# The four turns of an attention step behind the twelve products of its projection

## The edit

In every step but those of the first block, the twelve products of the projection run one after another and the signal that they are done comes behind the twelfth. The turn of the 128x512 tile, which stood behind the sixth product, now stands behind the twelfth; the wait for VectorE's copy of the turned probabilities stands between projection and turn, as before between its first half and the turn.

```diff
                 if part and not first:
-                    project(*part, range(KT // 2))
+                    project(*part, range(KT)).then_inc(done, 1)
                 if behind:
                     wait(pe, probT_dve, n + 1)
                 if g == 0 and has(s - 1):
...
                 if g == 3 and has(a):
                     wait(pe, k_rot, a + 1)
                     turned(qk[:, 1, :]).then_inc(kT_mm, 1)
-                if part:
-                    project(*part, range(KT) if first else range(KT // 2, KT), first).then_inc(done, 1)
+                if part and first:
+                    project(*part, range(KT), first).then_inc(done, 1)
                 if behind:
                     values(n)
```

## What the kernel has to compute

```python
qkv = hidden_states @ Wqkv
q, k, v = jnp.split(qkv, 3, axis=-1)
q = rope(rmsnorm(q, q_norm_w).reshape(b, s, NH, HD), cos, sin)
k = rope(rmsnorm(k, k_norm_w).reshape(b, s, NH, HD), cos, sin)
v = v.reshape(b, s, NH, HD)
scores = jnp.einsum('bqhd,bkhd->bhqk', q, k) * scale
scores = jnp.where(mask[None, None, :, :], scores, jnp.float32(-jnp.inf))
probs = jax.nn.softmax(scores, axis=-1)
o = jnp.einsum('bhqk,bkhd->bqhd', probs, v).reshape(b, s, h)
x = _layernorm(x + o @ Wo, axis=-1)
```

## The kernel as it stood

| | us |
|---|---|
| median of 3 runs | 1138.63 (1137.46 to 1139.06) |
| profiled execution, its time / its span | 1138.86 / 1137.0 |
| PE busy, whole span | 1074.6 (95%) |
| stretch 200 to 300 us (attention): PE / DVE / ACT / POOL busy | 98.33 / 79.43 / 64.23 / 78.19 |
| granted clock in that stretch | 1.00 |

### Profiler output for the unedited kernel

The page is one execution under the profiler, slowest core; times in us unless marked ns, Lnnn a source line. Parts: engine busy times, 40 slices in busy tenths (PEclk is TensorE's granted clock), DMA queues, the critical chain, the costliest instruction groups (busy, mean ns, idle before and its releaser), DMA issues.

```text
span 1137.0 us, 19461 instructions
## 1 busy us (share of the span) xinstructions
PE 1074.6 (95%) x7063; PEld 853.6 (75%) x7063; DVE 707.5 (62%) x1100; ACT 560.8 (49%) x1191; POOL 387.2 (34%) x529
## 2 busy tenths in 40 slices
PE   4899999999999869999899999999999999999995
PEld 3677777777777649888777777777777888888884
DVE  4887778777777741574455555556554575465465
ACT  4566666666666631332366656656653343343330
POOL 4677886787777610000011110111102221011012
PEclk8999999999999965998999999999999999999998
DMA  6111112111120014232789999999987384175132
GB/s 196 50 30 30 31 30 53 37 30 31 30 58 22 20 54 131 84 94 74 256 303 361 361 345 351 362 360 362 363 272 231 113 248 122 47 237 164 54 111 74
DMA packets 123710, 175.78 MB, mean 155 GB/s; under 512 B 10624, under 2 KB 64256, under 8 KB 123616
## 3 DMA queue, kind: packets, MB, share of 16 engines
q1 hardware_dynamic: 117936, 155.92, 42.1%
q0 software_dynamic: 5680, 18.62, 5.1%
HBM read 155.90 MB, written 18.61 MB: 153 GB/s over the span
## 4 chain that ended last, share of the span: by engine, by line
PE 55%; DVE 4%; DMA 1%; issue 1%; ACT 1%; SPq 0%; POOLq 0%; POOL 0%; DVEq 0%; ACTq 0%
PE down_ps L1362 9%; PE gate_ps L1302 3%; PE gate_ps L1303 3%; PE gate_ps L1304 3%; PE up_ps L1304 3%; PE up_ps L1303 3%; PE up_ps L1302 3%; PE down_ps L1318 3%; PE down_ps L1320 3%; PE down_ps L1319 3%; PE gate_ps L1343 3%; PE up_ps L1261 2%; PE gate_ps L1344 2%; PE gate_ps L1345 2%; PE up_ps L1343 2%; PE up_ps L1345 2%
## 5 line engine op out<-in xcount | busy, mean ns | idle before, releaser
L874 POOL DMA_INDIRECT rows<-x_dram,token_i x39 | 37.8, 970 | 364.2 <-PE gate_ps L1329 257.2
L1175 DVE TENSOR_TENSOR gu_lo<-e_raw,gu_hi 128x1408 fp32r<-128x1408 f32 x78 | 126.6, 1623 | 53.7 <-ACT gu_hi L945 53.1
L316 ACT ACTIVATE prob<-score_ps,nbias 128x256 f32<-128x256 f32 x256 | 119.8, 477 | 8.9 <-DVE nbias L412 8.6
L945 ACT CAST gu_hi<-e_raw 128x1408 fp32r<-128x1408 f32 x78 | 106.6, 1366 | 34.3 <-DMA e_raw<-in_We_gu 31.7
L256 POOL TENSOR_TENSOR probT<-probT,masks 128x256 f32<-128x256 f32 x128 | 97.3, 781 | 64.7 <-DVE probT L433 64.6
L1362 PE MATMUL down_ps<-ed_raw,y 128*128 128x512 f32 (+1 forms) x234 | 106.9, 593 | 0.6 <-ACT y L965 0.6
L1123 DVE TENSOR_TENSOR work<-work,up_ps 128x512 f32<-128x512 f32 x44 | 30.2, 687 | 115.3 <-PE up_ps L1304 111.1
L412 DVE TENSOR_REDUCE nbias<-score_ps 128x2 f32<-128x512 f32 x128 | 88.5, 691 | 4.4
L925 ACT ACTIVATE work<-gate_ps 128x512 f32<-128x512 f32 x44 | 26.3, 598 | 119.6 <-PE gate_ps L1304 119.5
L324 ACT COPY probT<-probT_ps 128x512 f32<-128x512 f32 x64 | 37.6, 587 | 91.1 <-PE probT_ps L540 91.1
L506 PE MATMUL proj_ps<-wqkv_lo,xT_hi 128*128 128x512 f32 x180 | 78.7, 437 | 0.0
(11 more groups left out here) (204 smaller groups left out, 2866.3 us busy)
## 6 DMA issues: line engine op xcount, KB each, us to landing
e_raw<-in_We_gu SPq DMA_DIRECT2D x78, 704.0 KB
ed_raw<-in_We_down SPq DMA_DIRECT2D x39, 512.0 KB
raw_ring<-in_Ws_gu SPq DMA_DIRECT2D x58, 256.0 KB
wd_raw<-in_Ws_down SPq DMA_DIRECT2D x44, 256.0 KB, 3.8
expert_rows<-rows SPq DMA_DIRECT2D x39, 256.0 KB
gu_raw<-in_Ws_gu SPq DMA_DIRECT2D x30, 256.0 KB
ed_raw<-in_We_down SPq DMA_DIRECT2D x39, 192.0 KB
xT_in<-in_xT SPq DMA_DIRECT2D x16, 256.0 KB, 2.8
```

The costliest lines, as they stand in the source:

```text
L316: nc.scalar.activation(prob[:, g % 2, h, :], score_ps[:, h, 0:2 * P], ACT.Exp, bias=nbias[:, s % 2, head:head + 1], scale=1.0, accum_out=r ...
L945: nc.scalar.copy(e_hi[:, part, :], src).then_inc(e_hi_made, 1)
L1175: nc.vector.tensor_tensor(e_lo[:, part, :], src, e_hi[:, part, :].bitcast(FP32), ALU.subtract).then_inc(e_lo_made, 1)
```

## Expected

The prediction took TensorE's list, busy 98 of 100 us, to bound the attention. About 43 steps paying 0.6 us (26 us) and some 13 paying 0.3 us (4 us) made it 30 us slower: 1169 us, between 1157 and 1181.

## Measured

The kernel now needs 3.4% more time.

| | before | after |
|---|---|---|
| median, us | 1138.85 (1137.46 to 1141.34, 4 runs) | 1177.49 (1173.04 to 1179.26, 4 runs) |
| ratio after / before | | 1.0342, interval 1.0316 to 1.0367 |
| profiled execution, its time / its span, us | 1138.86 / 1137.0 | 1173.04 / 1171.2 |
| start of the router's products, behind the attention, us | 423.8 | 462.6 |

The kernel became 38.6 us slower. The loss lies in the attention: the router's first product, which starts once the attention is done, comes 38.8 us later in the trace. What follows it is untouched by the change; in this execution it took 708.6 us against 713.2 us, and runs of one kernel spread by as much.

What follows compares the result with a forecast made beforehand.

Steps and rivals of the forecast that it cites:

- The slide of the turn: In each attention step, six more products ahead of the turn delay ScalarE's copy and last exponential by about 1.4 us.
- the slack against that slide: Last exponential ends at 212.06 us, fourth score product needs its bank at about 212.85: slack 0.8 us, wait about 0.6 us.
- The steps that already waited for GpSimd's masking of the turned probabilities: Some 13 attention steps, already waiting about half a microsecond, overlap most of the new wait: about 0.3 us each, 4 us.
- The saving of 0.08 us a step: On TensorE, one 0.48 us product becomes 0.40 us, some 4.5 us in all; about 1132 us if scores do not wait.
- The finished projection: In each attention step, the signal that the projection is done comes about 0.35 us earlier.

## Afterwards

### Why the prediction was right, and what it mis-sized

The prediction said slower, 1169 us, between 1157 and 1181; measured were 1177.49 us.

The main cause: in each step the turned tile now leaves TensorE about 1.4 us later, ScalarE copies it between the exponentials of heads 0 and 1 and those of heads 2 and 3, and the next scores of TensorE must wait for those last two, whose PSUM banks they write. In one head group of four the turned tile holds the keys of the next block, and there the scores wait for them almost as long. Steps of 5.8 us in three groups, and of 6.27 us in one, all became steps of 6.65 us. With ScalarE's copy moved behind the exponentials in two of the four head groups alone, the changed kernel fell from 1177.49 to 1159.94 us, while the same move in the kernel before left it at 1137.88 us against 1138.01 us. For the group with the keys the cause is read from the trace alone, as no run took both waits away.

The slide of the turn was right. It was put at about 1.4 us. The copy started 2.11 us behind the projection's first product before (208.44 to 210.55 us) and 3.53 us behind it after (213.06 to 216.59 us): 1.42 us. The last exponential, with the read of its sum, ended 3.62 us behind that product before and 5.04 us after, again 1.42 us.

The step that was mis-sized is the slack against that slide. The prediction let the fourth score product begin about 0.2 us behind the first, at 212.85 us, and so took the slack for 0.8 us and the loss for 0.6 us a step. In the trace of before the four products begin together: each takes about 0.44 us, and the four together 0.45 us; their weight loads start together at 212.64 us. So the slack was 212.64 less 212.06, 0.58 us, and the loss a step is 0.87 us: 1.42 less 0.58 is 0.84, and the 0.05 us from ScalarE's last read to the load it frees (218.10 to 218.15 us) make up the rest within 0.02 us. The Trainium skill says in "TensorE: Matmul & The Clock Gate", section "The mechanism", that products in different row groups of the array overlap and that TensorE starts and ends products in program order. The traces agree: the four heads lie in four groups of 32 rows, one late head holds the second round of all four, and the loads of that round begin only with the late head's own, at 218.15 us. With the turn behind the ninth product the slide is half, about 0.7 us, the slack eats most of it, and the kernel took 1145.0 us, 7.0 us above the kernel before.

The prediction also left out that in one group of four the next scores read the turned tile itself, the keys. They are done at 211.24 us in a changed step where the last exponential ends at 211.44 us; both waits run side by side and the step is 6.65 us like the others, so this cost nothing on top. But freeing the exponentials alone does not free that step: with the copy moved behind the exponentials in all groups, the changed kernel stayed at 1164.46 us, and that step took 7.22 us.

The steps that already waited for GpSimd's masking of the turned probabilities were put at 0.3 us each; one of them went from 6.26 us (turns of probabilities at 201.33 and 207.59 us) to 6.65 us, 0.39 us. With the prices measured, 43 steps of 0.87 us and 13 of 0.39 us make 42.5 us, against a prediction of 30 us. The trace shows 40.2 us at the turned tile in the first step of the last block (426.83 against 386.60 us), and 38.8 us at the router. The steps of the last block and the output projection behind it gave 1.4 us back; which of them did so was not taken apart.

The saving of 0.08 us a step, by which a faster kernel was argued, did not exist. In the unbroken run one dear product is gone, and from the last product to what follows it takes 0.23 us (215.72 to 215.95 us) instead of 0.33 us (211.52 to 211.85 us). But the turns, 0.35 us ahead of a product, take 0.53 us ahead of the values (215.95 to 216.48 us), which uses up both. The values start 3.42 us behind the first product after the change and 3.41 us before it (208.44 to 211.85 us). So even without the wait there was nothing to gain on TensorE's list: the changed kernel's steps of group 0, with the copy out of the way of the exponentials, took 5.79 us against 5.80 us.

The finished projection did come earlier, its last product starting 2.66 us behind the first instead of 3.08 us. Part of it reached GpSimd's masking: TensorE's waits for it fell from 6.6 us in 14 (40 to 370 us) to 3.8 us in 14 (40 to 400 us, about the same blocks). But that wait now lies beside the wait for the exponentials, and nothing of it shows in the time. It comes back where the exponentials are out of the way: with the copy moved in two groups, TensorE waited 7.1 us for the masking in 13 waits (50 to 370 us), and in six of the blocks these steps took 6.7 us against 6.27 us before the change.

### What to carry to other kernels

A result that another engine takes in the middle of its list has a deadline of its own. Before an engine's work is put in one run, look up what stands behind the consumer's copy in its list, when that has to be done, and compare this slack with the slide. Slack that is left over is worth nothing: with these exponentials made earlier in two groups, the kernel before took 1137.88 us against 1138.01 us. Beyond the slack every step pays the rest, here 0.87 us in most steps. Where several small products run side by side, count the deadline from the first of them, not from the last. And when a copy is moved out of the way of other work, look at who takes that copy next: here the keys of the next block hung on it, and moving it in all groups lost 21.5 us in a kernel that had no need of it.

### What the runs showed of the hardware

A pack of products that run side by side looks busy while it waits for one of its members: the four score products are one merged record of 1.32 us with two waits in it, and TensorE's busy share was still 96.5% (98.33% before) while three steps of four grew by 15%. The weight loads show these waits, with their releasers. And turns of 128x128 in front of products with 32 output columns cost 0.18 us more than in front of products with 128 (0.53 against 0.35 us to the next product's start), which is what the unbroken run saves elsewhere. The two kinds of product differ in more than their columns, and no run took that apart.
